# Removing the found maxima of a sort by match-and-replace, with the node steps of four engines in another order

## The chip, the core and the metric

The kernel runs on one core of a Trainium2 chip. The metric is the device time of one execution in microseconds (us), from the first to the last instruction and the little that lies around them.

## What is computed

128 small graphs of 128 nodes with 64 features each pass four layers. Each layer adds its result to x after a layer normalisation and a ReLU of its input. Only the last layer matters for the sort:

```
h = relu(layernorm(x))
e_k = exp(-10 * (distances[..., None] - 0.1 * arange(150)) ** 2)
h1  = ssp(einsum('bijk,kf->bijf', e_k, W1) + b1)       # ssp(v) = softplus(v) - log 2
w_l = ssp(einsum('bijf,fg->bijg', h1, W2) + b2)
x = x + sum(h[:, :, None, :] * w_l, axis=2)            # distances is adj
```

The other three layers are a Chebyshev graph convolution of four orders, a normalised graph convolution, and an attention by cosines. About a quarter of `adj` is non-zero: the kernel collects the non-zero entries of each row and computes `w_l` for those alone.

## The kernel before

**Tiles and periods.** A tile is four graphs (G = 4), with a graph's node on the partition; there are 32 tiles. A period handles the last layer of one tile t, in nine units (u = 0 to 8) of 1024 columns. On ScalarE a unit is an exponential `rbf` (L664), `exp1` (L668), `log1` (L673) and `exp2` (L678); on TensorE it is `arg` (L879), `layer1` (L889) and `layer2` (L900); on VectorE it is the two halves of `tree` (`pair`, L1368 and L1370), which take a product over neighbours; on GpSimd it is `product` (L573). The first four periods and the last two are written out, the rest is a loop of two periods.

**Node steps.** Between the parts of the units stand the steps of the other layers: for tile t the attention, for tile t+1 the two convolutions and the ranking of its rows, for tile t+2 the sort, and for tile t-1 the closing sums. Each engine runs its instructions in the order in which they are written. The tables `PE_AT`, `ACT_AT`, `DVE_AT` and `POOL_AT` give each step a slot from 0 to 35; four slots belong to a unit, and unit u's parts stand between slots 4u and 4u+3. TensorE's `layer1` and `arg` come before slot 4u and its `layer2` between 4u+1 and 4u+2. On VectorE the halves of `tree` for the unit u-1 come after slots 4u+1 and 4u+2. Semaphores order the engines among themselves.

**The sort.** For each of 128 rows of each of four graphs it takes the 56 largest values in seven rounds. `sort_max` (L1183) writes a graph's eight largest values of `srt_w` into `srt`. `sort_remove` (L1190) then sets these to zero: it compares the 128 values with the eighth largest and multiplies by the result (`is_lt`, `mult`), one scalar_tensor_tensor for each graph, whose two tensor inputs are the same 128 columns. The last round has no removal, so a tile has 24 removals by 128 columns. A one-element memset of `gate` (L1181) stands ahead of each `sort_max`.

**The ranking.** For tile t+1, `delta` (L961 to L963) and `ranks` (L1245) compare counts of the rows, `rank_mm` (L970) makes ranks, `perms` (L1252, four instructions) makes permutations of them, and `rank_parts` (L980) applies these. On GpSimd `close_sums` (L588 to L596, six instructions) adds up the logarithms that ScalarE's `log2` (L688) took, and `norm_rows` (L550) follows ScalarE's `copy_nT` (L729).

Of the kernel before, what the change touches and what calls it, by code (L numbers as in the profile page):

```python
# [35 lines left out]
ALU = mybir.AluOpType  # L36
# [34 lines left out]
PE_AT = {"adjT": 3, "hT0": 8, "cheb3": 10, "cheb2": 13, "h2T_mm": 13, "cheb1": 14, "nT_mm": 15, "delta": 16,
    "cheb0": 16, "D_mm": 17, "rank_mm": 19, "dots": 19, "rank_parts0": 21, "rank_parts1": 24, "sT_mm": 25, "hT1": 27,
    "pT_mm": 28, "sperm": 29, "att_mm": 29, "permT": 30, "hw": 33, "gcn_mm": 35}
ACT_AT = {"copy_adjT": 6, "copy_hT0": 11, "twice_b3": 12, "twice_b2": 15, "copy_h2T": 15, "copy_nT": 18, "log21": 19,
    "log_D": 20, "recip_D": 21, "copy_ranked0": 24, "copy_ranked1": 27, "exp_logits": 28, "log20": 28, "copy_sR": 29,
    "copy_pT": 30, "copy_hT1": 30, "copy_permT": 35}
DVE_AT = {"counts": 0, "lnA1": 1, "lnB1": 2, "ln_var_A1": 3, "ln_var_B1": 3, "ln_out_A1": 4, "split_parts": 4,
# [3 lines left out]
    "combine": 26, "remove5": 26, "attend": 30, "gcn_y": 31, "ln_var_B2": 31, "check_ranked": 31, "max6": 34,  # L81
    "gcn_x2": 35, "ln_out_B2": 35}
POOL_AT = {"ln_square_A1": 0, "ln_square_B1": 0, "ln_power_A1": 1, "ln_power_B1": 1, "norm_square": 5,
    "norm_power": 5, "degree_power": 6, "count_diag": 7, "norm_rows": 8, "close_sums": 13, "ln_square_A2": 15,
    "ln_power_A2": 20, "degree_scale": 21, "count_sum": 25, "ln_square_B2": 28, "ln_power_B2": 28}


def tables():
# [40 lines left out]
def adjacency_layers(nc, x, adj, theta, wk, beta, w1, b1, w2, b2, c32, c16, out):  # L129
# [6 lines left out]
    with ExitStack() as ctx:  # L136
# [730 lines left out]
        def _(pe):  # L867
# [215 lines left out]
            def period(k, p, nxt, nxt2):  # L1083
# [88 lines left out]
        def _(dve):  # L1172
# [225 lines left out]
            for e in range(2):  # L1398
                r = slice(F * e, F * e + F)
                dve.tensor_copy(th[r, 2:4, r], thin[r, 2:4, :])  # L1400
                dve.tensor_copy(thz[r, (F + 1) * e:(F + 1) * e + F], thin[r, 2, :])
                m = dve.tensor_tensor(th[r, 0:2, r], thin[r, 0:2, :], thin[r, 2:4, :], ALU.subtract)
# [20 lines left out]
                                     op0=ALU.max, op1=ALU.max)  # L1423
# [82 lines left out]
            for i in range(2):  # L1506
# [13 lines left out]
                                     op0=ALU.max, op1=ALU.max).then_inc(check_step, 1)  # L1520
# [54 lines left out]
```

## Time and profile before

| what | value |
|---|---|
| median of 3 runs | 1532.03 us (1530.54 to 1534.24) |
| the profiled execution's own time | 1530.85 us |
| its span | 1529.1 us |
| busy: TensorE, VectorE, ScalarE, GpSimd | 1307.5, 1394.1, 1230.3, 869.4 us |
| mean granted TensorE clock | 0.929 |

The profile is of one execution. PE is TensorE, DVE VectorE, ACT ScalarE and POOL GpSimd. A busy time is the time covered by an engine's instructions. Successive VectorE instructions overlap in the records by nearly 0.1 us, so the step from one start to the next is less than a duration.

### The profile page before, as it was taken

The numbers are of one execution on the slowest core, as the hardware profiler recorded it, in microseconds if no ns is written. First come the engines' busy times: TensorE is split into PE (matmuls) and PEld (weight loads), VectorE is DVE, ScalarE is ACT, GpSimd is POOL, SyncE is SP. The second block draws the span as 40 slices with busy tenths as digits, with TensorE's granted clock in tenths as the row PEclk, the third lists the DMA queues.
The fourth block names the chain that finished last, engine by engine and source line by source line (L and its number), as shares of the span: only waits on it lengthen the run. The fifth ranks groups of instructions, "written<-read, shape, count | busy, mean of one in ns | idle before, by whom it ended". The sixth has DMA issues, their size and how long they took to land.

```text
span 1529.1 us, 33204 instructions
## 1 busy us (share of the span) xinstructions
PE 1307.5 (86%) x10223; PEld 687.4 (45%) x10223; DVE 1394.1 (91%) x4066; ACT 1230.3 (80%) x1703; POOL 869.4 (57%) x1173
## 2 busy tenths in 40 slices
PE   3888888888888898988888988888888889888884
PEld 2544444444444444544444544444444445444442
DVE  7799999989999899998989999899898998989964
ACT  1598888888878888887888878888788977878994
POOL 1355665755556655556655656655566554666564
PEclk9999999999989999998999999999899998999997
DMA  2001000111000111000100000101000000000000
GB/s 55 18 26 29 12 22 26 29 29 28 12 19 25 28 28 28 4 28 25 28 28 28 4 24 28 28 28 28 4 24 28 28 28 4 24 28 28 18 12 14
DMA packets 78709, 35.59 MB, mean 23 GB/s; under 512 B 37392, under 2 KB 78352, under 8 KB 78608
## 3 DMA queue, kind: packets, MB, share of 16 engines
q1 hardware_dynamic: 78608, 34.59, 8.1%
q14 instruction: 80, 0.66, 0.2%
q8 instruction: 21, 0.34, 0.1%
HBM read 21.99 MB, written 12.58 MB: 23 GB/s over the span
## 4 chain that ended last, share of the span: by engine, by line
DVE 53%; PE 20%; issue 13%; ACT 8%; POOL 4%; DVEq 1%; ACTq 0%; POOLq 0%
DVE srt_w L1190 12%; DVE pair L1368 9%; DVE srt L1183 6%; PE ps_v L900 5%; PE ps_v L889 4%; DVE pair L1370 4%; POOL sq L514 3%; DVE ln_sum L1257 3%; PE ps_a L926 2%; ACT wbuf L678 2%; DVE perm L1252 2%; DVE h L1268 2%; ACT hbuf L673 2%; PE ps_a L936 2%; DVE xc L1259 2%
## 5 line engine op out<-in xcount | busy, mean ns | idle before, releaser
L668 ACT ACTIVATE sbuf<-ps_v,b1c 128x1024 f32<-128x1024 f32 x288 | 326.2, 1133 | 59.8 <-PE ps_v L889 59.8
L889 PE MATMUL ps_v<-ebuf,w1z 64*128 64x512 f32 x1152 | 366.3, 700 | 0.2
L900 PE MATMUL ps_v<-hbuf,w2bd 64*64 64x512 f32 x2304 | 338.8, 660 | 30.3 <-ACT wbuf L678 30.3
L673 ACT ACTIVATE hbuf<-sbuf 128x1024 f32<-128x1024 f32 x288 | 312.3, 1084 | 0.0
L678 ACT ACTIVATE wbuf<-ps_v 128x1024 f32<-128x1024 f32 x288 | 303.5, 1054 | 4.8 <-DVE pair L1368 3.2
L1368 DVE SCALAR_TENSOR_TENSOR pair<-wbuf,einv,pair 128x512 f32<-128x512 f32 x384 | 287.9, 750 | 3.9 <-ACT wbuf L678 3.4
L1190 DVE SCALAR_TENSOR_TENSOR srt_w<-srt_w,srt 128x128 f32<-128x128 f32 x640 | 282.1, 502 | 0.4
L514 POOL TENSOR_TENSOR sq<-xc 128x256 f32<-128x256 f32 x128 | 123.9, 968 | 148.4 <-DVE xc L1259 148.2
L518 POOL TENSOR_TENSOR var<-var,eps 128x4 f32<-128x4 f32 x128 | 51.0, 398 | 269.3 <-DVE var L1264 269.3
L879 PEld LDWEIGHTS ps_arg<-ranked,c16s 128*128 128x128 f16 x1792 | 86.7, 102 | 242.4 <-issue 170.1
L664 ACT ACTIVATE ebuf<-ps_arg 128x512 f32<-128x512 f32 x288 | 177.5, 616 | 6.3 <-PE ps_arg L879 6.3
L573 POOL TENSOR_TENSOR prod<-pair 128x256 f32<-128x256 f32 x160 | 128.1, 800 | 85.3 <-DVE pair L1368 85.3
L1183 DVE MAX8 srt<-srt_w 128x8 f32<-128x128 f32 x768 | 166.3, 277 | 0.4
L889 PEld LDWEIGHTS ps_v<-ebuf,w1z 64*128 64x128 f32 x1152 | 102.0, 204 | 91.5 <-issue 55.4
L520 POOL TENSOR_TENSOR rstd<-var,expo 128x4 f32<-128x4 f32 x128 | 133.8, 1046 | 10.0
L879 PE MATMUL ps_arg<-ranked,c16s 128*128 128x128 f16 (+6 forms) x1792 | 131.3, 207 | 1.0 <-ACT ebuf L664 1.0
L900 PEld LDWEIGHTS ps_v<-hbuf,w2bd 64*64 64x64 f32 x2304 | 63.7, 137 | 92.2 <-issue 81.2
L1370 DVE TENSOR_SCALAR pair<-wbuf,einv 128x512 f32<-128x512 f32 x192 | 92.9, 484 | 4.5 <-issue 3.8
L926 PE MATMUL ps_a<-th,hT 128*128 128x128 f32 x384 | 88.4, 331 | 1.2 <-ACT b2x L708 0.5
L926 PEld LDWEIGHTS ps_a<-th,hT 128*128 128x128 f32 x384 | 61.5, 211 | 61.7 <-issue 45.0
L714 ACT CAST ranked<-ps_rank 128x512 f16<-128x512 f32 x64 | 37.7, 588 | 43.5 <-PE ps_rank L980 43.5
L538 POOL TENSOR_TENSOR dinv<-rsp,expo 128x4 f32<-128x4 f32 x32 | 52.9, 1652 | 34.3 <-DVE rsm L1293 34.3
(193 smaller groups left out, 2459.1 us busy)
## 6 DMA issues: line engine op xcount, KB each, us to landing
adj_t<-in_adj SPq DMA_DIRECT2D x32, 256.0 KB, 2.9
adj_c<-in_adj SPq DMA_DIRECT2D x32, 256.0 KB, 3.4
x_t<-in_x SPq DMA_DIRECT2D x32, 128.0 KB, 3.0
x_h<-x SPq DMA_DIRECT2D x32, 128.0 KB, 1.7
x_h<-h SPq DMA_DIRECT2D x32, 128.0 KB, 1.8
out<-ofin SPq DMA_DIRECT2D x32, 128.0 KB, 2.0
c32s<-in_table SPq DMA_DIRECT2D x1, 387.0 KB, 5.5
c16s<-in_table SPq DMA_DIRECT2D x1, 384.0 KB, 4.3
```

The costliest lines, as they stand in the source:

```text
L514: pool.tensor_tensor(o[:, :, :], a[:, :, :], a[:, :, :], ALU.mult).then_inc(ln["sq"], 1)
L664: act.activation(e_of(j), ps_arg[:, :], ACT.Exp).then_inc(e_done, 1)
L668: act.activation(sbuf1[q][:, :], ps_v1[:, :], ACT.Exp, bias=b1c[:, 0:1]).then_inc(s1_done, 1)
L673: act.activation(hbuf[q][:, :], sbuf1[q][:, :], ACT.Ln, bias=1.0).then_inc(h_done, 1)
L678: act.activation(wbuf[q][:, :], ps_v2[:, :], ACT.Exp).then_inc(w_done, 1)
L879: m = pe.matmul(ps_arg[:, 128 * i + c:128 * i + c + r], c16s[:, H_ARGW + 128 * j:H_ARGW + 128 * j + 128], ranked[p][:, n, 0:r], start=True ...
L889: m = pe.matmul(ps_v1[:, 512 * i:512 * i + 512], w1z[k, i, :], e_of(u)[k, :], start=True, stop=True)
L900: m = pe.matmul(ps_v2[o, 512 * e:512 * e + 512], w2bd[k, k], hbuf[q][k, 512 * i:512 * i + 512], start=True, stop=True)
L926: return pe.matmul(ps_a[:, n * h:n * h + n], hT[:, h, :], w, start=True, stop=stop)
L1183: m = dve.max(srt[:, g, 8 * r:8 * r + 8], (srt_w if r else adj_t[p])[:, g, :])
L1190: m = dve.scalar_tensor_tensor(out=srt_w[:, g, :], in0=v, scalar=srt[:, g, 8 * r + 7:8 * r + 8], in1=v, op0=ALU.is_lt, op1=ALU.mult)
L1368: m = dve.scalar_tensor_tensor(out=a, in0=w, scalar=einv[:, 0:1], in1=a, op0=ALU.add, op1=ALU.mult)
```

## The change

The removal becomes `match_replace`: it takes the eight values in `srt` and the 128 columns, and writes the columns with each of the eight values replaced by 0.0. There are again four for each round, each one instruction in the program. A memset of `gate` now stands ahead of each removal too. The four tables of slots are others.

```diff
 def sort_remove(T, k, p, r):
     dve.wait_ge(sort_step, SORT_STEPS * T + 2 * r + 1)
+    dve.memset(gate[:, :], 0.0)
     for g in range(G):
-        v = (srt_w if r else adj_t[p])[:, g, :]
-        m = dve.scalar_tensor_tensor(out=srt_w[:, g, :], in0=v, scalar=srt[:, g, 8 * r + 7:8 * r + 8], in1=v,
-                                     op0=ALU.is_lt, op1=ALU.mult)
+        m = dve.match_replace(srt_w[:, g, :], srt[:, g, 8 * r:8 * r + 8], (srt_w if r else adj_t[p])[:, g, :], 0.0)
     m.then_inc(sort_step, 1)
...
-POOL_AT = {"ln_square_A1": 0, "ln_square_B1": 0, "ln_power_A1": 1, "ln_power_B1": 1, "norm_square": 5,
+POOL_AT = {"ln_square_A1": 0, "ln_square_B1": 0, "ln_power_A1": 0, "ln_power_B1": 0, "count_sum": 1, "norm_square": 5,
```

VectorE, in the second period of the program, from the third round of the sort on. In the order before, a pair, the difference `d`, the third `MAX`, the count over `adj_t`, and the third removal follow each other:

```order
L1368 SCALAR_TENSOR_TENSOR pair<-wbuf,einv,pair 128x512
L1280 TENSOR_TENSOR d<-ps_a,b3x 128x256
L1181 MEMSET gate 128x1
L1183 MAX srt<-srt_w 128x8 x4
L1240 TENSOR_SCALAR junkn,cnts<-adj_t 128x512
L1190 SCALAR_TENSOR_TENSOR srt_w<-srt_w,srt 128x128 x4
L1245 TENSOR_SCALAR later<-ps_rank 128x512
L1285 TENSOR_TENSOR x<-ps_a,x_t 128x256
```

The same place in the changed kernel, whose line numbers are one lower from here on:

```order
L1279 TENSOR_TENSOR d<-ps_a,b3x 128x256
L1244 TENSOR_SCALAR later<-ps_rank 128x512
L1181 MEMSET gate 128x1
L1183 MAX srt<-srt_w 128x8 x4
L1367 SCALAR_TENSOR_TENSOR pair<-wbuf,einv,pair 128x512
L1251 TENSOR_SCALAR perm<-c16s,ps_rank 128x128 x4
L1284 TENSOR_TENSOR x<-ps_a,x_t 128x256
L1256 TENSOR_REDUCE ln_sum<-x 128x4
L1258 SCALAR_TENSOR_TENSOR xc<-ln_sum,x 128x256
L1367 SCALAR_TENSOR_TENSOR pair<-wbuf,einv,pair 128x512
L1188 MEMSET gate 128x1
L1190 MATCH_REPLACE srt_w<-srt,srt_w 128x128 x4
```

The ranking (`later`, `perm`) now stands ahead of the third removal, with a pair before and behind the four `perm`.

TensorE, the same period, at unit 4, from the multiplication by `nTm` on. Before:

```order
L1025 MATMUL ps_b<-nTm,nT 128x512
L900 MATMUL ps_v<-hbuf,w2bd 64x512 x4
L970 MATMUL ps_rank<-ones,later 128x1 x4
L1031 MATMUL ps_b<-h2T 128x128 x4
L889 MATMUL ps_v<-ebuf,w1z 128x512 x2
L879 MATMUL ps_arg<-ranked,c16s 128x80 x4
L879 MATMUL ps_arg<-ranked,c16s 128x32 x4
L879 MATMUL ps_arg<-ranked,c16s 128x8 x4
L879 MATMUL ps_arg<-ranked,c16s 128x4 x8
L980 MATMUL ps_rank<-perm,parts 32x128 x16
L900 MATMUL ps_v<-hbuf,w2bd 64x512 x4
```

And in the changed kernel, from `rank_mm` on:

```order
L970 MATMUL ps_rank<-ones,later 128x1 x4
L926 MATMUL ps_a<-th,hT 128x128
L936 MATMUL ps_a<-d,adj_tr 128x64 x2
L926 MATMUL ps_a<-th,hT 128x128
L936 MATMUL ps_a<-d,adj_tr 128x64 x2
L1025 MATMUL ps_b<-nTm,nT 128x512
L980 MATMUL ps_rank<-perm,parts 32x128 x16
L900 MATMUL ps_v<-hbuf,w2bd 64x512 x4
L1031 MATMUL ps_b<-h2T 128x128 x4
```

`rank_mm` and `rank_parts`, which wait for VectorE's `later` and `perm`, now stand ahead of `layer2` of unit 4 instead of behind it.

GpSimd, the same period. Before, `dinv` and `diag` stand ahead of `nTm`, and a product ahead of the closing sums:

```order
L560 TENSOR_TENSOR nrm<-n,half 128x4
L538 TENSOR_TENSOR dinv<-rsp,expo 128x4
L540 TENSOR_TENSOR dinv<-dinv,rsm 128x4
L525 TENSOR_TENSOR diag<-c16s,cnts 128x512
L550 TENSOR_TENSOR nTm<-nT,c32s 4x512
L573 TENSOR_TENSOR prod<-pair 128x2x128
L588 TENSOR_TENSOR lq<-lq 128x2x256
L591 TENSOR_TENSOR sT<-lq 128x256
```

And in the changed kernel:

```order
L525 TENSOR_TENSOR diag<-c16s,cnts 128x512
L560 TENSOR_TENSOR nrm<-n,half 128x4
L573 TENSOR_TENSOR prod<-pair 128x2x128
L550 TENSOR_TENSOR nTm<-nT,c32s 4x512
L588 TENSOR_TENSOR lq<-lq 128x2x256
L591 TENSOR_TENSOR sT<-lq 128x256
```

`diag` moved ahead of `nrm`, `dinv` went behind the closing sums, and the closing sums follow `nTm` directly.

## Rows read from the trace of the kernel before

**Rows 1.** The page: span, busy time of each engine, and the chain that ended last

```profile
span 1529.1 us, 33204 instructions
PE 1307.5 (86%) x10223; PEld 687.4 (45%) x10223; DVE 1394.1 (91%) x4066; ACT 1230.3 (80%) x1703; POOL 869.4 (57%) x1173
...
DVE 53%; PE 20%; issue 13%; ACT 8%; POOL 4%; DVEq 1%; ACTq 0%; POOLq 0%
```

**Rows 2.** VectorE's groups by line: out<-in, count | busy us, mean ns

```profile
L1190 DVE SCALAR_TENSOR_TENSOR srt_w<-srt_w,srt 128x128 f32<-128x128 f32 x640 | 282.1, 502 | 0.4
L1183 DVE MAX8 srt<-srt_w 128x8 f32<-128x128 f32 x768 | 166.3, 277 | 0.4
...
L1190 DVE SCALAR_TENSOR_TENSOR srt_w<-adj_t,srt 128x128 f32<-128x128 f32 x128 | 36.1, 341 | 0.1
```

**Rows 3.** The removals' line alone: count, duration min/median/max in ns

```profile
L1190 DVE SCALAR_TENSOR_TENSOR srt_w<-srt_w,srt x640: 335/346/2704, 8.2 to 1428.4; 128x128 f32<-128x128 f32 x160
```

**Rows 4.** VectorE in order of time, one period: start, us, instructions merged

```profile
713.72 3.75 DVE L1190 SCALAR_TENSOR_TENSOR srt_w<-srt_w,srt 128x128 f32<-128x128 f32 x4
...
721.34 1.27 DVE L1252 TENSOR_SCALAR perm<-c16s,ps_rank 128x128 f16<-128x128 f16 x4
...
724.00 1.13 DVE L1190 SCALAR_TENSOR_TENSOR srt_w<-srt_w,srt 128x128 f32<-128x128 f32 x4
725.05 0.68 DVE L1333 TENSOR_REDUCE rmax<-logit 128x4 f32<-128x512 f32 x1
725.65 0.29 DVE L1183 MAX8 srt<-srt_w 128x8 f32<-128x128 f32 x1
725.68 0.06 DVE L1181 MEMSET gate<- 128x1 f32 x1
725.86 0.66 DVE L1183 MAX8 srt<-srt_w 128x8 f32<-128x128 f32 x3
```

**Rows 5.** GpSimd in order of time, the same stretch

```profile
713.86 1.26 POOL L588 TENSOR_TENSOR lq<-lq 128x512 f32<-128x512 f32 x1
715.19 0.72 POOL L591 TENSOR_TENSOR sT<-lq 128x256 f32<-128x256 f32 x1
715.99 0.73 POOL L593 TENSOR_TENSOR sT<-sT,kmat 128x256 f32<-128x256 f32 x1
716.80 1.20 POOL L596 TENSOR_TENSOR sT<-sT,lq 128x160 f32<-128x160 f32 x3
```

**Rows 6.** The chain in order of time, removals of 2 us or more: start, us

```profile
116.34 4.59 DVE srt_w L1190 x4
...
160.89 4.05 DVE srt_w L1190 x4
...
344.10 3.67 DVE srt_w L1190 x4
...
1409.63 4.59 DVE srt_w L1190 x4
```

**Rows 7.** VectorE in order of time: the smallest operations beside each other

```profile
708.54 0.17 DVE L1292 TENSOR_SCALAR rsp<-b2x 128x4 f32<-128x4 f32 x1 [1.26 <-ACT b2x L708]
708.62 0.16 DVE L1293 TENSOR_SCALAR rsm<-b2x 128x4 f32<-128x4 f32 x1
```

**Rows 8.** VectorE in the opening sort, rounds that follow each other directly

```profile
8.15 1.14 DVE L1190 SCALAR_TENSOR_TENSOR srt_w<-srt_w,srt 128x128 f32<-128x128 f32 x4
9.34 0.29 DVE L1183 MAX8 srt<-srt_w 128x8 f32<-128x128 f32 x1
```

**Rows 9.** ScalarE in order of time, from the logarithm to the exponential ahead of a pair

```profile
712.52 0.82 ACT L688 ACTIVATE lq<-prod 128x760 f32<-128x760 f32 x1
...
717.27 1.05 ACT L673 ACTIVATE hbuf<-sbuf 128x1024 f32<-128x1024 f32 x1
718.22 1.02 ACT L678 ACTIVATE wbuf<-ps_v 128x1024 f32<-128x1024 f32 x1
...
721.25 1.11 ACT L668 ACTIVATE sbuf<-ps_v,b1c 128x1024 f32<-128x1024 f32 x1 [2.01 <-PE ps_v L889]
```

More of the change, by code:

```diff
@@ L68 @@
 NC16 = 640 + 128 * SG
[L71 to L76, printed above, removed]
@@ L77 @@
-DVE_AT = {"counts": 0, "lnA1": 1, "lnB1": 2, "ln_var_A1": 3, "ln_var_B1": 3, "ln_out_A1": 4, "split_parts": 4,
[3 rows of a table removed]
-    "combine": 26, "remove5": 26, "attend": 30, "gcn_y": 31, "ln_var_B2": 31, "check_ranked": 31, "max6": 34,
-    "gcn_x2": 35, "ln_out_B2": 35}
-POOL_AT = {"ln_square_A1": 0, "ln_square_B1": 0, "ln_power_A1": 1, "ln_power_B1": 1, "norm_square": 5,
-    "norm_power": 5, "degree_power": 6, "count_diag": 7, "norm_rows": 8, "close_sums": 13, "ln_square_A2": 15,
-    "ln_power_A2": 20, "degree_scale": 21, "count_sum": 25, "ln_square_B2": 28, "ln_power_B2": 28}
+PE_AT = {"adjT": 0, "hT0": 9, "cheb3": 10, "cheb2": 12, "h2T_mm": 12, "cheb1": 14, "nT_mm": 14, "delta": 15,
+    "cheb0": 16, "D_mm": 16, "rank_mm": 16, "rank_parts0": 17, "dots": 18, "hT1": 21, "rank_parts1": 22, "sT_mm": 25,
+    "pT_mm": 26, "sperm": 27, "hw": 28, "att_mm": 29, "gcn_mm": 30, "permT": 31}
@@ new lines @@
+ACT_AT = {"copy_adjT": 8, "copy_hT0": 11, "twice_b3": 13, "twice_b2": 17, "copy_h2T": 17, "copy_nT": 17, "log21": 17,
+    "log_D": 21, "recip_D": 22, "copy_ranked0": 22, "copy_ranked1": 27, "exp_logits": 27, "copy_sR": 28,
+    "copy_pT": 30, "copy_hT1": 30, "log20": 32, "copy_permT": 35}
+DVE_AT = {"lnA1": 0, "lnB1": 0, "ln_var_A1": 1, "counts": 2, "count_adj": 4, "ln_var_B1": 6, "ln_out_A1": 6,
[3 rows of a table added]
+    "max5": 29, "combine": 30, "attend": 30, "gcn_y": 30, "remove5": 31, "check_ranked": 31, "ln_var_B2": 34,
+    "max6": 35, "gcn_x2": 35, "ln_out_B2": 35}
@@ L88, in tables @@
+POOL_AT = {"ln_square_A1": 0, "ln_square_B1": 0, "ln_power_A1": 0, "ln_power_B1": 0, "count_sum": 1, "norm_square": 5,
+    "norm_power": 7, "count_diag": 7, "norm_rows": 14, "close_sums": 16, "degree_power": 20, "ln_square_A2": 20,
+    "ln_power_A2": 20, "degree_scale": 24, "ln_square_B2": 28, "ln_power_B2": 33}
 def tables():
```

6 rows, old and new, of the table DVE_AT are left out of this document.

## The prediction, made before the changed kernel ran

> **What bounds the kernel now.** I began with the page. VectorE is busy for 91% of the span, TensorE for 86% and ScalarE for 80%, and the chain that ended last spends 53% of the span on VectorE and 13% in issue, which is mostly VectorE between its own instructions [rows 1]. So VectorE sets the pace for about two thirds of the time, and a microsecond that it gives up somewhere is worth about 0.66 us at the end. TensorE and ScalarE are not far behind; no large gain on VectorE can come through whole.
>
> Then the groups by line. The removals of the sort take 282.1 + 36.1 = 318.2 us of VectorE [rows 2], nearly a quarter of its busy time. The reader should look at the means. The same instruction on the same 128 columns takes 341 ns where it reads `adj_t` (first round) and 502 ns where it reads `srt_w` (rounds two to six) [rows 2]. The tensor's name can't be the reason, because the median of the second kind is 346 ns and its maximum 2704 ns [rows 3]: most are as fast, and some are held up for long.
>
> The order of time shows where. In one period a group of four removals takes 3.75 us, from 713.72 to 717.47, and the next one of the same form 1.13 us [rows 4]. In the same stretch GpSimd runs the closing sums without a pause, from 713.86 to 718.00 [rows 5], and the four removals end one for one with GpSimd's instructions. So a VectorE instruction that reads two tensors of SBUF waits while GpSimd works on one of its own. That is what I take as the cause. The last view is the chain in order of time: in every other period this piece stands on it at nearly full length, 4.6 us for four removals [rows 6].
>
> **The change, part by part. Removals: what goes.** A clean group takes 1.13 us; 768 removals are 192 groups, 192 × 1.13 = 217 us. The recorded 318.2 us holds therefore 318.2 - 217 = 101 us of waiting. Of this the chain shows 21 pieces over 2 us: fifteen of 4.6, two of 4.05 and four of 3.67 us, of which [rows 6] has the first and the last of the fifteen and one of each other kind. Their excess over 1.13 us is 15 × 3.46 + 2 × 2.92 + 4 × 2.54 = 68 us. A `match_replace` reads one tensor of 128 columns and a list of eight, so if it needs no second read of the columns it passes beside GpSimd. This term is **-68 us**; in the other periods the chain runs elsewhere in that stretch, and I count nothing for them.
>
> The Trainium skill bears on both halves. "SBUF — State Buffer", section "SBUF: two separate sides", says that VectorE and GpSimd share one pair of ports, held by whoever starts first for a whole instruction, and that VectorE contends for it when it has two SBUF inputs or runs in a 2-port mode; the stretch at 713.72 agrees, with four removals in 3.75 us instead of 1.13 [rows 4, 5]. "VectorE: DVE Perf Modes", section "Two Vector instructions with no wait between them", has the match-and-replace as two instructions, a load of the values and the replacement, with one input each; no run here shows it yet.
>
> **Removals: what comes.** No row shows a `match_replace`; rows bound it. From below: it streams 128 columns as `MAX8` does, whose three in a row take 0.66 us at 0.28 each, a step of (0.66 - 0.28) / 2 = 0.19 us [rows 2, 4]. Between: the eight values have to be fetched first, and the smallest operations follow each other in 0.08 us [rows 7]; together 0.27 us. From above: neither step overlaps anything, 0.16 us for the small one [rows 7] and 0.28 for the large [rows 2], together 0.44 us. The clean removal of today has a step of (1.13 - 0.34) / 3 = 0.263 us [rows 2, 4], which is itself `MAX8`'s step and 0.07 us for its scalar from memory. I take 0.27, the value in between, because small operations do follow each other in 0.08 here. That is 768 × 0.007 = 5 us more on VectorE, **+3 us** at 0.66. The ends are 768 × (0.19 - 0.263) × 0.66 = -37 us and 768 × (0.44 - 0.263) × 0.66 = +90 us.
>
> By the skill's cycle table ("VectorE: DVE Perf Modes", section "The TRN2 errata") a step would be 58 cycles and one for each element at 0.96 GHz, an estimate of 0.07 + 0.19 = 0.26 us for the two instructions, and the term would be 0.
>
> **Memsets.** 192 more of `gate`. The first `MAX8` behind one starts 0.21 us ahead of the second instead of 0.19 [rows 4], so a memset costs 0.02 us: 192 × 0.02 × 0.66 = **+2 us**; its whole 0.06 us would be 8.
>
> **A round without a gap.** In the new order the fifth removal is followed directly by the sixth `MAX`, which needs it. Without other work between, the next start is 0.05 us after the group's end (9.34 against 8.15 + 1.14) [rows 8], instead of 0.08 us ahead of it (725.05 against 724.00 + 1.13) [rows 4]. 0.13 × 32 × 0.66 = **+3 us**.
>
> **What takes the removals' place.** GpSimd's closing sums still last about 4 us [rows 5], and they now follow `nTm` directly. They start when ScalarE's logarithm is done (712.52 + 0.82 [rows 9]). In the new table that logarithm stands just ahead of `log1` (1.05 us) and `exp2` (1.02 us) [rows 9], the pair follows `exp2`, and the four `perm` follow the pair. So the pair begins about 2.1 us after the logarithm and the `perm` about 0.7 us later, while GpSimd is still adding for another 1 to 2 us. A pair has two SBUF inputs, and the `perm` go from SBUF to SBUF; I take both as held. I take 0.36 us for a pair (half of an instruction of 0.72 [rows 5]) and 0.8 us for the `perm`, which meet some two of the last four instructions (0.73 + 1.20 = 1.93 us together [rows 5]): 1.16 us a tile, 32 × 1.16 × 0.66 = **+24 us**. The bounds are 0, if they meet nothing, and what the removals lose in this period, 3.75 - 1.13 = 2.6 us, or 55 us in all.
>
> **The other moves.** TensorE meets `rank_parts` ahead of `layer2` of unit 4. Now it meets it behind that `layer2`, and ScalarE idles 2.01 us ahead of its next `exp1` anyway [rows 9]. The wait changes its place; I count 0. As a bound to either side I take a third of that idle time, 0.7 us a tile or 22 us, since ScalarE still has an `exp1` (1.11 us) and a `log1` (1.05 us) [rows 9] to fill in. `dinv` goes behind the closing sums and is needed late; its cover is the whole next unit. SP's order stays as it is.
>
> **Sum.** -68 + 3 + 2 + 3 + 24 = -36 us. Against the profiled execution, 1530.85 us (the span and 1.75 us around it), that is **1495 us**; the median of the three runs lies 1.2 us above the profiled one, which changes nothing.
>
> **The rivals.** *The load and the replacement do not overlap (slower).* Place: all 768 removals; price 0.44 us each. For it: the replacement needs the eight values just loaded, and such an operation is not in the trace. Against it: VectorE's operations follow each other here 0.08 us before the end of the one in front, even small ones [rows 4, 7]. The sum becomes 1495 + 87 = 1582 us. It decides at 36 / (768 × 0.66) = 0.07 us over my 0.27, that is at 0.34 us for a removal; up from there the kernel is slower. The skill has a rule on this side: the same page, section "The DRAIN you can't avoid", says that a VectorE operation starts only when the pipe is empty. By that rule two operations would always cost their full lengths; the trace's step of 0.19 us against a duration of 0.277 for `MAX8` [rows 2, 4] does not agree for independent ones.
>
> *Others wait in the removals' place (about no change).* The pair, the `perm` and `xc` lose the whole 2.6 us in each tile: 1530.85 - 68 + 8 + 55 = 1526 us. For it: GpSimd's time is not shortened, and VectorE still has two-input work in the same slots. Against it: the `max`, the match, and the operations that read PSUM there should pass.
>
> *TensorE's new order costs more than the port gives.* `layer2` of unit 4 waits for the `perm`, so that a delay of VectorE there reaches ScalarE at once, at full weight: 32 × (2.6 + 0.7) = 106 us instead of 24, 1577 us. For it: `rank_parts` needs two trips to VectorE ahead of that `layer2`. Against it: ScalarE idles there already.
>
> **How the numbers follow.** 0.58 for my forecast (its own range 1460 to 1525, from the bounds of the collisions and of the load hidden wholly), 0.24 for the load that does not overlap (anywhere from 1534 to 1582), 0.11 for others in the removals' place (1520 to 1535), 0.07 for TensorE's order. The lower end, with a cheaper removal and few collisions, is 1495 - 37 - 18 = 1440 us. The upper, half way into the first rival, is 1560. About a measurement of this kernel can tell 0.2% (3 us) from no change. Faster: 0.58 and half of the third case, 0.64. Within 0.2%: 0.07. Slower: 0.29.
>
> **What would show it.** In the profile of the changed kernel: the match-and-replace at one steady duration, in the stretch of the closing sums too, and no group of four beyond 1.2 us; a step of 0.26 to 0.28 us for a load and a replacement (0.34 or more makes me wrong); pieces of `perm` beyond 0.8 us for four and longer pairs beside the closing sums, by about 1.2 us a tile; VectorE's busy time down by 60 to 80 us; ScalarE's idle time ahead of `exp1` at that place about 2 us, as now. If the second read was not the cause of the waiting, the new removals will be held too.

## The result and the profile after

| what | before | changed |
|---|---|---|
| median | 1531.28 us (1523.76 to 1534.24, 4 runs) | 1445.41 us (1444.52 to 1460.17, 4 runs) |
| ratio, 95% interval | | 0.9469 (0.94 to 0.9538) |
| the profiled execution's own time | 1530.85 us | 1445.84 us |

The changed kernel is 86 us faster. In a later sitting its ratio was 0.9476 (0.945 to 0.9503). I had forecast 1495 us, 36 us faster: the direction and the range held, but less than half of the gain was foreseen.

The page of the changed kernel, which answers to [rows 1]:

```profile
span 1444.0 us, 34125 instructions
PE 1276.7 (88%) x10223; PEld 679.3 (47%) x10223; DVE 1300.8 (90%) x5026; ACT 1221.0 (85%) x1703; POOL 836.1 (58%) x1173
...
DVE 52%; issue 20%; PE 17%; ACT 8%; DVEq 1%; POOL 1%; ACTq 0%; POOLq 0%
```

VectorE's busy time fell by 1394.1 - 1300.8 = 93.3 us, and the span by 85.1. So VectorE idles 143.2 us instead of 135.0, nearly the same: the gain is busy time of VectorE, and the span fell by nine tenths of it. This sum (span = VectorE's busy time + its idle time) is the instrument for all that follows.

The removals' line alone, which answers to [rows 3] (duration min/median/max in ns):

```profile
L1190 DVE MATCH_VALUE_LOAD srt_w<-srt,srt_w x640: 70/81/97, 7.3 to 1350.4; 128x8 f32 x160
L1190 DVE MATCH_REPLACE8 srt_w<-srt,srt_w x640: 264/275/286, 7.3 to 1350.5; 128x128 f32<-128x128 f32 x160
```

A `match_replace` is two instructions, a load of the eight values and a replacement. The longest of 640 replacements takes 286 ns, where the old removal reached 2704 ns. The removals are not held up any more.

VectorE in order of time in one period, the stretch of the closing sums, which answers to [rows 4]:

```profile
717.36 1.06 DVE L1367 SCALAR_TENSOR_TENSOR pair<-wbuf,einv,pair 128x512 f32<-128x512 f32 x1
718.34 1.68 DVE L1251 TENSOR_SCALAR perm<-c16s,ps_rank 128x128 f16<-128x128 f16 x4
...
721.85 0.09 DVE L1190 MATCH_VALUE_LOAD srt_w<-srt,srt_w 128x8 f32 x1
721.88 0.06 DVE L1188 MEMSET gate<- 128x1 f32 x1
721.92 0.28 DVE L1190 MATCH_REPLACE8 srt_w<-srt,srt_w 128x128 f32<-128x128 f32 x1
722.12 0.08 DVE L1190 MATCH_VALUE_LOAD srt_w<-srt,srt_w 128x8 f32 x1
722.19 0.28 DVE L1190 MATCH_REPLACE8 srt_w<-srt,srt_w 128x128 f32<-128x128 f32 x1
```

And GpSimd there, which answers to [rows 5]:

```profile
716.61 1.26 POOL L588 TENSOR_TENSOR lq<-lq 128x512 f32<-128x512 f32 x1
...
719.88 1.45 POOL L596 TENSOR_TENSOR sT<-sT,lq 128x160 f32<-128x160 f32 x3
```

From one replacement's start to the next it is 722.19 - 721.92 = 0.27 us, load included. The memset lies inside the first load. Where the next `MAX` follows its removals directly, it starts 0.04 us after their end:

```profile
731.56 0.27 DVE L1190 MATCH_REPLACE8 srt_w<-srt,srt_w 128x128 f32<-128x128 f32 x1
731.87 0.29 DVE L1183 MAX8 srt<-srt_w 128x8 f32<-128x128 f32 x1
```

And the closing sums now hold up a pair (1.06 us instead of 0.74) and the four `perm` (1.68 instead of about 0.8), just as the prediction had them.

VectorE's groups by line (count | busy us, mean ns | idle before). Of the kernel before:

```profile
L1368 DVE SCALAR_TENSOR_TENSOR pair<-wbuf,einv,pair 128x512 f32<-128x512 f32 x384 | 287.9, 750 | 3.9 <-ACT wbuf L678 3.4
L1259 DVE SCALAR_TENSOR_TENSOR xc<-ln_sum,x 128x256 f32<-128x256 f32 x96 | 42.4, 441 | 3.3
L1252 DVE TENSOR_SCALAR perm<-c16s,ps_rank 128x128 f16<-128x128 f16 x128 | 39.9, 372 | 0.4 <-PE ps_rank L970 0.4
L1268 DVE SCALAR_TENSOR_TENSOR h<-xc,rstd 128x256 f32<-128x256 f32 x32 | 30.3, 948 | 0.9 <-POOL rstd L520 0.9
L1203 DVE TENSOR_SCALAR nz<-srt 128x224 f32<-128x224 f32 x32 | 17.1, 533 | 23.2 <-issue 23.1
```

Of the changed kernel:

```profile
L1367 DVE SCALAR_TENSOR_TENSOR pair<-wbuf,einv,pair 128x512 f32<-128x512 f32 x384 | 300.9, 784 | 7.4 <-ACT wbuf L678 7.1
L1251 DVE TENSOR_SCALAR perm<-c16s,ps_rank 128x128 f16<-128x128 f16 x128 | 51.9, 465 | 0.4 <-PE ps_rank L970 0.4
L1258 DVE SCALAR_TENSOR_TENSOR xc<-ln_sum,x 128x256 f32<-128x256 f32 x96 | 46.5, 484 | 3.3
L1267 DVE SCALAR_TENSOR_TENSOR h<-xc,rstd 128x256 f32<-128x256 f32 x32 | 20.5, 641 | 1.6 <-POOL rstd L520 1.6
L1202 DVE TENSOR_SCALAR nz<-srt 128x224 f32<-128x224 f32 x32 | 8.5, 267 | 0.1
```

The pair, the `perm` and `xc` have grown by 13.0 + 12.0 + 4.1 = 29 us, while `h` and `nz` have shrunk by 9.8 + 8.6 = 18 us. I had charged the first two and not looked at the last two. `h` still takes over half as long again as `hcur`, which has the same columns (641 against 418 ns), so part of its waiting may be left.

### The profile page after: what moved, and what is told of

Read it like the earlier page. It is cut to its first block, busy times and chain, and to the rows that moved or that the text cites. A ratio compares the mean times of both kernels' runs of the same rounds, so it can differ in the third digit from the quotient of the medians.

```text
span 1444.0 us, 34125 instructions
## 1 busy us (share of the span) xinstructions
PE 1276.7 (88%) x10223; PEld 679.3 (47%) x10223; DVE 1300.8 (90%) x5026; ACT 1221.0 (85%) x1703; POOL 836.1 (58%) x1173
## 4 chain that ended last, share of the span: by engine, by line
DVE 52%; issue 20%; PE 17%; ACT 8%; DVEq 1%; POOL 1%; ACTq 0%; POOLq 0%
DVE srt_w L1190 9%; DVE pair L1367 9%; DVE srt L1183 7%; PE ps_v L900 5%; DVE pair L1369 4%; PE ps_v L889 3%; DVE perm L1251 3%; DVE ln_sum L1256 3%; DVE var L1263 2%; ACT wbuf L678 2%; PE ps_a L926 2%; ACT hbuf L673 2%; PE ps_b L1031 2%; PE ps_a L936 1%; DVE junkn L1239 1%
## 5 line engine op out<-in xcount | busy, mean ns | idle before, releaser
L900 PE MATMUL ps_v<-hbuf,w2bd 64*64 64x512 f32 x2304 | 333.9, 650 | 45.8 <-ACT wbuf L678 44.9
L668 ACT ACTIVATE sbuf<-ps_v,b1c 128x1024 f32<-128x1024 f32 x288 | 325.5, 1130 | 52.4 <-PE ps_v L889 52.4
L889 PE MATMUL ps_v<-ebuf,w1z 64*128 64x512 f32 x1152 | 351.1, 675 | 0.3 <-ACT sbuf L668 0.3
L1367 DVE SCALAR_TENSOR_TENSOR pair<-wbuf,einv,pair 128x512 f32<-128x512 f32 x384 | 300.9, 784 | 7.4 <-ACT wbuf L678 7.1
L514 POOL TENSOR_TENSOR sq<-xc 128x256 f32<-128x256 f32 x128 | 96.2, 751 | 213.2 <-DVE xc L1258 213.2
L573 POOL TENSOR_TENSOR prod<-pair 128x256 f32<-128x256 f32 x160 | 138.0, 862 | 74.0 <-DVE pair L1367 74.0
L518 POOL TENSOR_TENSOR var<-var,eps 128x4 f32<-128x4 f32 x128 | 60.0, 469 | 202.4 <-DVE var L1263 202.4
L1190 DVE MATCH_REPLACE8 srt_w<-srt,srt_w 128x128 f32<-128x128 f32 x640 | 169.1, 275 | 0.0
L889 PEld LDWEIGHTS ps_v<-ebuf,w1z 64*128 64x128 f32 x1152 | 97.1, 195 | 95.3 <-issue 71.4
L1369 DVE TENSOR_SCALAR pair<-wbuf,einv 128x512 f32<-128x512 f32 x192 | 92.8, 483 | 24.4 <-ACT wbuf L678 21.3
L550 POOL TENSOR_TENSOR nTm<-nT,c32s 4x512 f32<-4x512 f32 x32 | 40.4, 1263 | 33.5 <-ACT nT L729 33.1
L1031 PEld LDWEIGHTS ps_b<-h2T 64*128 64x128 f32 x256 | 40.6, 238 | 35.1 <-issue 33.0
```

What stands on the lines that cost most here:

```text
L668: act.activation(sbuf1[q][:, :], ps_v1[:, :], ACT.Exp, bias=b1c[:, 0:1]).then_inc(s1_done, 1)
L889: m = pe.matmul(ps_v1[:, 512 * i:512 * i + 512], w1z[k, i, :], e_of(u)[k, :], start=True, stop=True)
L900: m = pe.matmul(ps_v2[o, 512 * e:512 * e + 512], w2bd[k, k], hbuf[q][k, 512 * i:512 * i + 512], start=True, stop=True)
L1190: m = dve.match_replace(srt_w[:, g, :], srt[:, g, 8 * r:8 * r + 8], (srt_w if r else adj_t[p])[:, g, :], 0.0)
L1367: m = dve.scalar_tensor_tensor(out=a, in0=w, scalar=einv[:, 0:1], in1=a, op0=ALU.add, op1=ALU.mult)
L1369: m = dve.tensor_scalar(a, w, einv[:, 0:1], None, ALU.add)
```

## The experiments

My theory: the old removals wait because they read a second tensor of SBUF while GpSimd works; the swap takes the waiting away at an unchanged price, and the order adds collisions of others. The rivals: another cause of the waiting, a dear `match_replace`, and an order that matters by what it makes TensorE and ScalarE wait for. In all tables below, VectorE's idle time is the span less its busy time, from the profile of the run. Each ratio is against runs of the kernel before in the same sitting, whose medians were 1528.6 to 1531.3 us; "..." marks what is cut from an edit.

### The swap alone and the order alone

```diff
# e1_swap: before.  e2_order: after, with this edit reversed
+                dve.memset(gate[:, :], 0.0)
                 for g in range(G):
-                    v = (srt_w if r else adj_t[p])[:, g, :]
-                    m = dve.scalar_tensor_tensor(out=srt_w[:, g, :], in0=v, scalar=srt[...], in1=v, op0=ALU.is_lt, op1=ALU.mult)
+                    m = dve.match_replace(srt_w[:, g, :], srt[:, g, 8 * r:8 * r + 8], (srt_w if r else adj_t[p])[:, g, :], 0.0)
```

> The kernel before with match-and-replace and its memset alone, all tables of slots as before. Theory A (the waiting for the shared port was worth its full length, because a delay of VectorE comes back in every period): the groups beside the closing sums fall from 3.7 to 4.7 us to about 1.1, VectorE's busy time falls by about 95 us, and the time by 60 to 90 us, to 1440 to 1470; the order then gives the rest, 0 to 25 us. Theory B (the port alone is worth what my sum said, 0.66 of what stands on the chain, and the new order is what gave the rest): 1465 to 1480 us less nothing, a gain of 45 to 65 us, and the order alone 20 us or more.

> The changed kernel's order with the old removal (compare and multiply, no memset). Theory A: the removals stand behind the closing sums now, so few are held; what the order does is move them out of the way, and much of the gain comes without match-and-replace, 1450 to 1480 us. Theory B: the order is worth about 20 us by itself and the removals are held by other instructions of GpSimd, 1500 to 1520 us. If the order fits only the new removal, about 1530.

| kernel | median | ratio, 95% interval | VectorE busy | idle |
|---|---|---|---|---|
| before | 1531.28 us | | 1394.1 us | 135.0 us |
| swap alone | 1468.11 us | 0.9606 (0.9571 to 0.964) | 1324.0 us | 141.7 us |
| order alone | 1648.09 us | 1.0783 (1.0738 to 1.0828) | 1446.3 us | 197.9 us |
| both | 1445.41 us | 0.9469 (0.94 to 0.9538) | 1300.8 us | 143.2 us |

The swap alone gives 60 us. The order alone costs 120 us, where every theory had 1530 us or less, and yet on top of the swap it gives 23. The groups of the swapped kernel show what the swap does by itself to the others:

```profile
L1367 DVE SCALAR_TENSOR_TENSOR pair<-wbuf,einv,pair 128x512 f32<-128x512 f32 x384 | 300.5, 783 | 3.8 <-ACT wbuf L678 3.4
L1251 DVE TENSOR_SCALAR perm<-c16s,ps_rank 128x128 f16<-128x128 f16 x128 | 50.2, 451 | 0.4 <-PE ps_rank L970 0.4
L1258 DVE SCALAR_TENSOR_TENSOR xc<-ln_sum,x 128x256 f32<-128x256 f32 x96 | 49.6, 517 | 3.3
L1267 DVE SCALAR_TENSOR_TENSOR h<-xc,rstd 128x256 f32<-128x256 f32 x32 | 30.2, 945 | 0.9 <-POOL rstd L520 0.9
L1202 DVE TENSOR_SCALAR nz<-srt 128x224 f32<-128x224 f32 x32 | 17.0, 533 | 22.8 <-issue 22.7
```

The pair, `perm` and `xc` collide already here, in the old order: 12.6 + 10.3 + 7.2 = 30 us. With the removals' 101 us of waiting gone that makes -71, and VectorE's busy time fell by 70.1. TensorE's busy time fell too, from 1307.5 to 1249.2 us, and its granted clock rose from 0.929 to 0.971; no run parts this from VectorE's share of the 60 us. The order then shortens `h` (945 to 641 ns) and `nz` (533 to 267 ns), and `xc` a little (517 to 484 ns): 9.7 + 8.5 + 3.1 = 21 of the 23.2 us by which busy time falls again, with idle time equal within 1.5 us.

In the kernel with the order alone, the chip shows what the old removal does in the new places. The line, and then the waits (us in total, times, longest):

```profile
L1190 DVE SCALAR_TENSOR_TENSOR srt_w<-adj_t,srt x128: 335/346/1125, 5.2 to 1511.0; 128x128 f32<-128x128 f32 x128
```

```profile
ACT lnD L733 <- PE ps_b L1025: 166.4, 32, 7.5
PE ps_rank L970 <- DVE later L1245: 86.6, 23, 4.0
```

Removals of the first round now collide too (maximum 1125 ns), and so do those of the second round, where a group of four beside the closing sums takes 4.22 us, from 811.93. That group delays `later` behind it, which TensorE meets ahead of `nTm`'s multiplication (L1025); ScalarE's `lnD` then waits 5.2 us a tile.

### What makes the old removal wait

```diff
# e3_two_inputs: before
-                    m = dve.scalar_tensor_tensor(..., in0=v, scalar=srt[...], in1=v, op0=ALU.is_lt, op1=ALU.mult)
+                    m = dve.tensor_tensor(srt_w[:, g, :], v, v, ALU.min)
...
-            dve.tensor_scalar(flagi[...], flagf[...], 0.0, None, ALU.is_gt)...
+            dve.tensor_scalar(flagi[...], flagf[...], 0.0, None, ALU.is_lt)...
```

> The kernel before; the removal is tensor_tensor min of the columns with themselves, which has two inputs from SBUF and no scalar from memory, so nothing is removed and all seven rounds find the same eight values (the final flag is held at zero so that the general path stays off). If the second tensor read is what waits for GpSimd, the groups beside the closing sums still take 3 us or more and the others about 0.9. If the scalar read from memory is what waits, no group exceeds 1.2 us.

One execution: 1493.1 us. The kernel leaves the removing out. Its line:

```profile
L1190 DVE TENSOR_TENSOR srt_w<-srt_w x640: 274/283/2034, 6.9 to 1388.3; 128x128 f32<-128x128 f32 x160
```

Without a scalar from memory an instruction is shorter (median 283 instead of 346 ns), but its longest is still 2034 ns, and four beside the closing sums take 3.59 us. So the scalar is not what waits. In the swapped kernel, which reads the columns once, no replacement is held:

```profile
L1190 DVE MATCH_REPLACE8 srt_w<-srt,srt_w x640: 266/275/281, 7.2 to 1364.2; 128x128 f32<-128x128 f32 x160
```

Nor is `MAX8`, which reads the same columns once, in the kernel before (768 times, at most 295 ns). For the removal it is therefore the second reading of the columns that waits. The Trainium skill ("SBUF — State Buffer", section "SBUF: two separate sides") has this rule for two SBUF inputs, and both runs agree, even where the two inputs are the same columns.

A second input is not the only thing that is held: `perm` and `nz`, each a TENSOR_SCALAR with one tensor input, have a maximum of 777 and 739 ns in the kernel before against a minimum of 244 and 271. No run varies what these two have in common.

### What a microsecond of VectorE is worth

```diff
# e4_more_work: before.  e5_more_work_after: the changed kernel
+                for g in range(2):
+                    dve.max(spare[:, g, :], (srt_w if r else adj_t[p])[:, g, :])
```

> The kernel before with two more MAX8 in each round of the sort, into a spare tile, 448 in all, 448 x 0.193 = 86 us of VectorE work that nobody waits for. It measures what a microsecond of VectorE is worth. By my factor of 0.66 the time rises by 57 us to about 1588; if VectorE sets the pace fully, by 86 us to about 1617.

> The changed kernel with two more MAX of 128 columns in each round of the sort, written to a spare tile and used by nobody: 448 operations at a step of 0.193 us, 86 us of VectorE. The same in the kernel before gave +61 us, 0.71 for each. In the changed kernel VectorE's idle time in a period is as long as before. If the weight of VectorE's time is the same, +61 us, 1506 us; if VectorE is now less the bound, because the chain has 20% issue and TensorE less of it, +40 us or less; at full weight +86 us, 1531 us.

| kernel | median | ratio, 95% interval | VectorE busy | idle |
|---|---|---|---|---|
| before, more work | 1589.31 us | 1.0397 (1.0347 to 1.0447) | 1466.4 us | 121.5 us |
| changed, more work | 1565.48 us | 1.023 (1.0186 to 1.0275) | 1401.9 us | 165.2 us |

In the old order 86 us of work cost about 60 us, 0.7 for each, near my 0.66. But busy time rose by only 72.3 us (the removals lost 12.3 us of waiting), so for each microsecond of busy time it is 0.84, and idle time took up the rest. In the new order the same edit cost 120 us, 1.4 for each: busy time +101 and idle time +22. None of the theories had that. Two things go with it, and no run parts them. VectorE's wait for TensorE's product ahead of `cosm` (L1031, here L1032) went from 17.7 to 63.3 us, and the granted clock from 0.944 to 0.887, with TensorE's busy time up from 1276.7 to 1360.2 us (in the old order from 1307.5 to 1325.2).

### A removal moved by hand

```diff
# e6_move_removal: before
-    "max2": 15, "remove2": 16, ...
+    "max2": 15, "remove2": 18, ...
```

> The kernel before with the old removal; only the third removal moves on VectorE, from slot 16 to slot 18, behind the ranking and the sum x, so that instructions which read PSUM stand beside GpSimd's closing sums. If the waiting of the third group (2.9 us a tile, 92 us) is a matter of place, the group falls to 1.1 to 2 us and the time by 30 to 60 us, to 1470 to 1500. If it is a matter of the instruction alone wherever it stands, the group stays over 3 us and the time within 10 us of 1529.

1540.4 us, ratio 1.0064 (1.0035 to 1.0094); busy 1352.0, idle 189.2 us. I had expected a gain of 30 to 60 us. Busy time did fall by 42 us, three fifths of the swap's fall, and the kernel is 10 us slower. Two waits, before and in this kernel:

```profile
ACT ranked L714 <- PE ps_rank L980: 43.5, 47, 2.1
PE ps_rank L980 <- DVE perm L1252: 20.4, 26, 2.1
```

```profile
ACT ranked L714 <- PE ps_rank L980: 110.7, 61, 2.5
PE ps_rank L980 <- DVE perm L1252: 74.9, 30, 2.9
```

The perm come later, TensorE waits for them and ScalarE behind it. Less waiting on VectorE is worth only what its order lets through.

### Some tables old, some new

```diff
# swap alone, with tables of the changed kernel: e7 PE_AT, DVE_AT; e8 PE_AT, ACT_AT, DVE_AT; e9 PE_AT, DVE_AT, POOL_AT
-PE_AT = {"adjT": 3, ...    (before; and so on for the tables named)
+PE_AT = {"adjT": 0, ...    (changed)
```

> The swap with the new tables of TensorE and VectorE, ScalarE and GpSimd as before. The new order gave 23 us on top of the swap (1468 to 1445). Theory A (fewer meetings on the shared port at a period's end, and the ranking one step earlier): most of it, 1445 to 1455. Theory B (the gain needs GpSimd's order, with dinv behind the closing sums): 1465 to 1480.

> As the last, with ScalarE's new table too; only GpSimd is as before. If ScalarE's earlier copy of nT shortens the way to layer2 of unit 4, 5 to 10 us below the last; otherwise the same within 5. The difference to 1445 is what GpSimd's table gives.

> The swap with the new tables of TensorE, VectorE and GpSimd; only ScalarE as before. If GpSimd's table is what gives (dinv and diag out of the way of nTm and the closing sums), 1445 to 1452; if ScalarE's is needed, 1455 or more, since nTm then waits for a copy that comes behind log1.

| kernel | median | ratio, 95% interval | VectorE busy | idle |
|---|---|---|---|---|
| e7, TensorE and VectorE new | 1564.87 us | 1.0207 (1.0137 to 1.0277) | 1313.1 us | 257.5 us |
| e8, ScalarE new too | 1552.57 us | 1.0134 (1.0069 to 1.0199) | 1310.0 us | 241.3 us |
| e9, all but ScalarE new | 1492.12 us | 0.9758 (0.971 to 0.9806) | 1318.4 us | 175.0 us |

VectorE is less busy in all three than with the swap alone, and all three are slower than it, by idle time. With the other three tables new, GpSimd's decides about 107 us (e8 against the changed kernel) and ScalarE's about 47 (e9). For e7 and e8 I had expected at most 1480 us; for e9 the case in which ScalarE's table is needed (1455 us or more) came out.

### Single moves in the changed kernel

```diff
# each in the changed kernel, by itself
# e10_front_back, VectorE's slots of the first unit as before
+DVE_AT: "counts": 0, "lnA1": 1, "lnB1": 2, "ln_var_A1": 3, "ln_var_B1": 3, "ln_out_A1": 4, "split_parts": 4
# e11_parts_behind
-"rank_parts0": 17
+"rank_parts0": 18
# e12_close_later
-"close_sums": 16
+"close_sums": 18
# e13_both_later: e11 and e12
# e14_dinv_first
-"degree_power": 20
+"degree_power": 6
# e17_parts_cheb_behind: e11 and "cheb0": 17
```

> The changed kernel, with seven of VectorE's slots in the first unit as they were before (counts 0, layer norm A and B 1 to 4, splitting 4). Nothing is left out. The order's 23 us on top of the swap stand beside 18 us less waiting of VectorE for the port (h, nz and xc). If these steps' places against GpSimd's powers and squares are what gives it, VectorE's waiting goes up by 10 to 20 us again and the time to 1455 to 1462 us. If the order's gain is elsewhere (TensorE, the sort's rounds), the time stays at 1445 within 5 us.

> The changed kernel, with one step of TensorE moved by one slot: the first rank_parts comes behind layer2 of unit 4, as before the change, instead of ahead of it. Nothing is left out. By my prediction's zero for TensorE's moves it changes nothing, 1445 us within 3; if the wait for the perm ahead of layer2 costs what the old rival said, up to 2 us a tile, this kernel is faster, by up to 40 us; if TensorE's order feeds ScalarE and was part of the 23 us, it is slower by 5 to 15 us.

> The changed kernel, with GpSimd's closing sums two slots later (18 instead of 16), behind the next product, away from the perm and the pair that now wait beside them. Nothing is left out. These two hold 28 + 16 us of VectorE's remaining waiting. If a microsecond of waiting is worth 0.7, and half of it goes, the time is 1445 - 15 = 1430 us; if other instructions with two inputs meet the sums in the new place, or the later sums keep TensorE and ScalarE waiting, it stays at 1445 or is slower, as the moved removal of the kernel before was.

> The changed kernel with both single moves, TensorE's first rank_parts behind layer2 and GpSimd's closing sums at 18. Nothing is left out. The first alone gave -36 us, the second -25 us. If they are two costs, one on TensorE's way to ScalarE and one of VectorE's port, they add up: 1445 - 61 = 1384 us. If both only relieve the same wait (perm held by the sums, layer2 waiting for perm), the second adds nothing: about 1409 us.

> The changed kernel, with one step of GpSimd back where it was before (degree_power at 6, ahead of diag and nTm, instead of 20, behind the closing sums). Nothing is left out. The new order as a whole gave -23 us though two of its moves cost 36 and 25 us, so others gain some 80. If the shorter way to nTm is the one (1.4 us for dinv's two instructions, in each of 32 tiles, with TensorE and ScalarE behind it), this kernel is slower by 30 us or more; by my prediction's zero for dinv it is the same within 5 us.

> The kernel with rank_parts behind layer2 (1409 us, the best so far) and one further slot of TensorE: cheb0 (the four L926 and L936) behind the multiplication by nTm instead of ahead of it. Nothing is left out. There ScalarE's lnD waits 1.07 us a tile for that multiplication, which stands behind 1.5 us of cheb0 on TensorE. If ScalarE's waits at this unit are what a shorter TensorE queue saves, 33 us of waiting go, up to 20 us of time: 1390 to 1405 us. If VectorE's x behind cheb0 then comes late, or VectorE sets the pace anyway, 1409 within 5 us or slower.

> The changed kernel itself, unchanged, on the same chip as the run beside it, to set the single moves against it there. Every theory expects 1445 us, within 5 us, a ratio of 0.944 within 0.005.

| kernel | median | ratio, 95% interval | VectorE busy | idle |
|---|---|---|---|---|
| changed, again (e18) | 1447.53 us | 0.9476 (0.945 to 0.9503) | 1300.6 us | 147.0 us |
| e10, first unit as before | 1621.89 us | 1.0607 (1.0586 to 1.0628) | 1332.6 us | 287.1 us |
| e11, rank_parts behind layer2 | 1409.45 us | 0.9205 (0.9184 to 0.9226) | 1296.1 us | 121.1 us |
| e12, closing sums later | 1420.39 us | 0.9278 (0.9258 to 0.9299) | 1288.7 us | 130.3 us |
| e13, both | 1423.8 us | 0.9307 (0.9277 to 0.9337) | 1287.2 us | 134.6 us |
| e14, dinv first | 1530.37 us | 1.0007 (0.9979 to 1.0035) | 1286.9 us | 241.7 us |
| e17, cheb0 behind too | 1412.87 us | 0.9247 (0.9225 to 0.9268) | 1297.3 us | 113.7 us |

**e11.** The best version came from one number. TensorE in order of time at unit 4; first in the changed kernel, then with the step behind:

```profile
718.54 1.12 PE L1025 MATMUL ps_b<-nTm,nT 4*128 4x512 f32 x2
720.07 0.41 PE L980 MATMUL ps_rank<-perm,parts 128*32 128x128 f16 x16 [0.41 <-DVE perm L1251]
720.41 1.09 PE L900 MATMUL ps_v<-hbuf,w2bd 64*64 64x512 f32 x8
```

```profile
704.37 1.12 PE L1025 MATMUL ps_b<-nTm,nT 4*128 4x512 f32 x2
705.42 1.09 PE L900 MATMUL ps_v<-hbuf,w2bd 64*64 64x512 f32 x8
706.44 0.41 PE L980 MATMUL ps_rank<-perm,parts 128*32 128x128 f16 x16
```

`layer2` starts 1.87 us after L1025's start in the first and 1.05 us in the second: TensorE had waited 0.41 us for the perm, and `layer2` stood behind that and the 0.41 us of `rank_parts`. The same steps are 1.88 and 1.05 us in the median over the tiles. 0.82 us x 32 = 26 us, of 27 between the two profiled spans (1444.0 and 1417.2 us; the profiled execution of e11 was the slowest of its five, 1419 us, and the medians differ by 36). ScalarE's wait for `layer1` (sbuf) goes from 52.4 us in all to

```profile
ACT sbuf L668 <- PE ps_v L889: 18.3, 33, 5.9
```

VectorE's collisions stay nearly as they were (busy -4.7 us): this gain is idle time, -22 us.

**e12.** With the closing sums later, `perm` meets nothing:

```profile
L1251 DVE TENSOR_SCALAR perm<-c16s,ps_rank x128: 242/253/259, 25.8 to 1346.3; 128x128 f16<-128x128 f16 x128
```

The four take 0.74 us in that period instead of 1.68, busy time falls by 12 us and the time by 25. `perm` alone gives up 28 us (51.9 to 24.1), but `logit` (24 to 32 us in all) and the other half of `tree` (L1369, 93 to 101 us) are longer instead. **e13** shows that these two are not separate: where the perm are not held, it matters little on which side of `rank_parts` `layer2` stands (1420 and 1424 us), and the later closing sums cost something that e11 alone doesn't pay. Neither of the values that I had set against each other (1384 us if they add up, 1409 if not) came out.

**e14.** GpSimd in order of time, with `dinv` first:

```profile
709.50 1.44 POOL L538 TENSOR_TENSOR dinv<-rsp,expo 128x4 f32<-128x4 f32 x1 [1.98 <-DVE rsm L1292]
...
711.18 1.04 POOL L525 TENSOR_TENSOR diag<-c16s,cnts 128x512 f16<-128x512 f16 x1
712.18 1.01 POOL L560 TENSOR_TENSOR nrm<-n,half 128x4 f32<-128x4 f32 x1
```

GpSimd idles 1.98 us for VectorE's `rsm`, then works on `dinv` until 711.2, with `diag` and `nrm` queued behind. TensorE takes `nrm` (L1020) ahead of the products with `diag` (L963), so ScalarE waits for the one and VectorE's `later` for the other:

```profile
ACT nT L729 <- PE ps_b L1020: 111.0, 32, 4.2
DVE later L1244 <- PE ps_rank L963: 92.8, 31, 3.5
```

The two were 26.8 and 3.2 us in the changed kernel. The second holds nine tenths of the 98.5 us by which VectorE's idle time rises. In the changed kernel this one position is worth 85 us.

**e10.** `nz` collides again (mean 533 ns, as before), and `hcur` (910 ns instead of 418), but busy time rises by 32 us only, and that is not the 176 us. VectorE stands in front of `var` until GpSimd's square is done, and `hcur` now comes behind `var`, the counts and the splitting:

```profile
DVE var L1263 <- POOL sq L514: 63.8, 33, 2.0
PE ps_a L920 <- DVE hcur L1267: 170.9, 31, 7.8
ACT hT L698 <- PE ps_a L920: 136.7, 31, 5.3
```

The three were 2.0, 44.1 and 14.6 us. **e17** took ScalarE's wait at `lnD` away (33 us to nothing), which turned up again as a wait for `rank_parts` (32 us): no gain.

These sizes hold to some 5 us: against the second sitting's 1447.53 us, or by the ratios, e11 gives 38 or 41 us, e12 27 or 30, and e14 costs 83 or 81.

### Single moves in the old order

```diff
# each in the kernel with the swap alone
# e15_swap_dinv_later
-"degree_power": 6
+"degree_power": 20
# e16_swap_sort_later: the thirteen slots of max and remove of the changed table
-"max0": 6, "remove0": 7, ... "max6": 34
+"max0": 10, "remove0": 12, ... "max6": 35
```

> The reverse: the order of before with match-and-replace (1468 us), and of the new order only the move of dinv behind the closing sums. Nothing is left out. If the shorter way to nTm gives by itself what the order gives, 1430 to 1445 us; if it needs the other engines' moves, or is worth nothing, 1468 within 5 us.

> The order of before with match-and-replace (1468 us), and of the new order only the thirteen slots of the sort on VectorE (first maximum at 10 instead of 6, third removal at 20 instead of 16, the others with them). Nothing is left out. If the gain of the order is that ranks and perm come ahead of the sort's middle rounds, so that TensorE and ScalarE wait less, this kernel takes most of it, 1400 to 1445 us. If the rounds only fill whatever place they get, 1468 within 10 us. If the rounds now stand between other work that waits, it is slower, as the removal moved alone was by 10 us.

| kernel | median | ratio, 95% interval | VectorE busy | idle |
|---|---|---|---|---|
| e15 | 1467.79 us | 0.9591 (0.956 to 0.9622) | 1320.9 us | 145.5 us |
| e16 | 1529.82 us | 1.0008 (0.9982 to 1.0034) | 1344.2 us | 183.4 us |

`dinv`'s move, worth 85 us in the new order, is worth nothing in the old one. There GpSimd waits for `rsm` in 14 periods, 34.7 us in all and 21.5 of them once at the start; in e14 it waits in all 32, 86.6 us. The sort's later slots cost 62 us by themselves. So no single one of these moves carries the order's gain. Why the new order's idle time is as low as the old one's, though most parts of it raise it alone, is shown only as far as these pairs go.

## Why the prediction was half right

**What bounds the kernel; the cause of the waiting.** The cause is right. The removals waited for GpSimd by their second reading (e1, e3), and no group of four exceeds 1.2 us now. The worth of VectorE's time was set too low: a microsecond of its busy time came to 0.84 in e4, 0.86 in e1 and 0.91 in the changed kernel, against my 0.66.

**The price of `match_replace`, the memsets, the adjacent round.** Right: the step is 0.27 us as taken, the memset lies under the load, and the load and the replacement overlap, so the first rival falls. The estimate of 0.26 us from the Trainium skill's cycle table ("VectorE: DVE Perf Modes", section "The TRN2 errata") agrees with the step; the two durations, 0.08 and 0.275 us, are longer than the 0.07 and 0.19 us that it adds up.

**The swap's sum.** My three terms, -68 + 3 + 2 = -63, meet the measured -60, but partly by cancelling. I counted 68 of 101 us of waiting, which is what 21 pieces on the chain held. With 32 tiles that is two in three, and not every other period. In fact all 101 went, 30 us of new collisions came, and the time fell by 0.86 of the 71 left. That two misses cancel here is luck.

**What takes the removals' place, +24.** Right in mechanism and in place: pair and perm are held by the closing sums. The size was 25 us of VectorE (13.0 + 12.0) against the 37 (1.16 x 32) that stand behind my +24; at 0.91 they come to 23, so the term is met by two errors that cancel. Taking perm out of it gave 25 us (e12). The swap brings these collisions in the old order too, so they are no cost of the new order.

**The failed step: "The other moves. The wait changes its place; I count 0."** The forecast charged the new order 24 + 3 = 27 us. Measured on top of the swap it gives 23: a miss of 50 us, which on this path, the swap first and the order after it, is the whole miss. Two things stand in that zero's place. The first: `h` and `nz` wait less for GpSimd. The groups of before showed their waiting: `h` took 948 ns, over twice what `hcur` takes for the same columns (414 ns), and `nz` 533 ns against a shortest of 271, and I had looked at the removals alone. The second: the moves that I counted at nothing are worth up to 176 us each in their company (e10, e14), and others cost (e11, e12), so most of it must cancel. I also named `rank_parts` ahead of `layer2` and found cover in ScalarE's idle 2.01 us [rows 9]; that cover is gone in the new order, and the step costs 36 us (e11). Its bound of 22 us was too small as well. The third rival, TensorE's order, had this mechanism; the perm's delay reaching ScalarE is what e11 took out, at a third of the 106 us that I gave it.

**A second step was mis-sized: "-68 us; in the other periods the chain runs elsewhere in that stretch, and I count nothing for them."** Without the path over the swap alone, the sum can be set beside the two profiles term by term. On VectorE the removals' waiting gave 101 us, `pair` and `perm` took 25, `xc` took 4, `h` and `nz` gave 18: 90 of the 93.3 us. With 0.91 for each, which is an estimate from 85.1 / 93.3, that is -92 + 23 + 4 - 17 us, where the forecast had -68 + 24 + 0 + 0, and 8 us more for price, memsets and round. Here the largest miss, 24 us, is the waiting of the periods counted at nothing. The two accounts differ because the parts don't add up (the order alone costs 120 us), and no run decides between them.

**The signs.** VectorE's busy time fell by 93 us, not 60 to 80. ScalarE's wait ahead of that `exp1` is 0.25 us in the changed kernel, not 2 us; at `lnD` it waits 1.07 us, where it waited 1.35 before. So this waiting did not change its place, it is gone there. ScalarE there in the changed kernel, which answers to the last of [rows 9]:

```profile
719.70 0.69 ACT L733 ACTIVATE lnD<-ps_b,epsc 128x512 f32<-128x512 f32 x1 [1.07 <-PE ps_b L1025]
...
723.50 1.11 ACT L668 ACTIVATE sbuf<-ps_v,b1c 128x1024 f32<-128x1024 f32 x1 [0.25 <-PE ps_v L889]
```

**What stays open.** Which combination of moves holds the new order's idle time down was not settled, nor why added work costs 1.4 us for each there, nor what part of any difference is TensorE's granted clock.

## What to carry to other kernels

- When one instruction's mean stands far above its median, look at all groups of that engine, not only the one that the change touches: what an order gives may be in the others. Where every instruction of a group is held, mean and median agree (`h` before: 944 shortest, 947 median, 954 longest), and only a like instruction elsewhere (`hcur`, 414 ns) gives it away.
- A change of order is not a sum of moves. The position of one step was worth 85 us in one order and 0 in the other, two gains of 36 and 25 us made 22 together. Where many moves come at once, a zero for them needs a range of their size, and afterwards single moves in the new order are worth a trial: one number gave a kernel of 1409 us, 2.5% below the changed one.
- Splitting the span into the pacing engine's busy and idle time tells at once whether a version differs by durations (collisions, prices) or by waits (order).

## What the chip showed that I had not expected

- A load of eight match values takes 81 ns and the replacement of 128 columns 275 ns, but the two follow each other in 0.07 and 0.20 us, so that the pair costs no more than one removal with a scalar from memory (0.27 against 0.263 us).
- A VectorE instruction whose two inputs are the same SBUF columns waits for GpSimd too (283 ns median, 2034 ns maximum).
- A small operand does not make a GpSimd instruction short: the power `dinv` of 128x4 took 1.44 us, and the product `diag` of 128x512 right behind it 1.04 us.
- The granted clock was 0.929 before, 0.944 changed, 0.971 with the swap alone, 0.883 in e10 and 0.98 in e12. TensorE's busy time goes against it (1307.5, 1276.7, 1249.2, 1342.3 and 1238.7 us). VectorE's idle time does not settle it: e16 idles 183.4 us at 0.961. How much of the differences above is the clock, no run separates.
